# DLRM tower on one core: 135 pair products of the last tile given to GpSimd, and four PSUM banks for one first layer

## The chip, the cores and the metric

The kernel runs on one core of a Trainium2 chip. The metric is the device time of one execution in microseconds (us). Five engines work beside each other: TensorE (PE, with its weight loads shown apart as PEld), VectorE (DVE), ScalarE (ACT), GpSimd (POOL) and SyncE (SP, which here only issues DMAs). They meet at semaphores.

## The reference

For each of 2048 rows, 32 embeddings of 16 numbers are fetched, the dot product of every pair of them is taken (496 pairs), 16 dense numbers are appended, and the 512 numbers go through three layers.

```python
e = jnp.stack([tbl_f[ids[:, f]] for f in range(32)], axis=1)      # 2048 x 32 x 16
row, col = _pair_indices(32)                                       # 496 pairs
z = jnp.sum(e[:, row, :] * e[:, col, :], axis=2)                   # 2048 x 496
h = jnp.concatenate([z, dense_ctx], axis=1)                        # 2048 x 512
h = jnp.maximum(h @ W_top1 + b_top1, 0.0)                          # 512
h = jnp.maximum(h @ W_top2 + b_top2, 0.0)                          # 256
y = h @ W_top3                                                     # 2048 x 1
```

## The kernel before, in words

The 2048 rows are 16 tiles of 128 rows, one row to a partition. Tiles go in pairs ("halves"). Each engine has its own instruction list, written out by hand in one function per engine; within an engine the order is the order of the code, and between engines there are only `wait_ge` and `then_inc` on semaphores. No scheduler moves anything.

For each tile, 15 of the 32 embeddings come from small tables that stand in SBUF: ACT makes one-hot masks, PE multiplies them with the tables (L744), DVE picks and adds (L601, L612). The other 17 are fetched by GpSimd, one indirect DMA each (L338). ACT spreads a tile's embeddings into PSUM and lengthens the row into a ring (L375, L376). DVE then multiplies the row with itself shifted by 1, 2, ... fields (L637, L640) and sums each product over its 16 numbers into `z` (L645). PE turns `z` (L801, through the identity matrix), ACT copies it out as `zT`, and PE runs the first layer (L848, 4 chunks of 128 inputs by 4 groups of 128 outputs), ACT the bias and relu (L413), PE the second layer (L859), ACT its relu (L421), PE the output (L893), ACT the copy of `y` (L427). PE does the layers in "turns": seven turns of two tiles, then tile 14 alone and tile 15 alone. Every turn's first layer puts its four groups `m` into two halves of `mlp_ps` in turn, so that group 2 waits for the relu of group 0, and group 3 for that of group 1.

The last tile (15) has an order of its own, since nothing follows to hide it. GpSimd gathers its fields up to 27 first; ACT spreads these 27 into PSUM and into `first_ring`, which lies in the one-hot buffer of the third table kind, no longer used by then (L384 to L386). In `last_pairs` DVE multiplies the 27 fields among themselves (13 shifts, 351 pairs, L685), sums them in three pieces of 128, 128 and 95 pairs, then does the pairs with the 5 late fields (L696, L701) and sums these in two pieces. So PE can start on `z` by blocks of 128: `end_transpose(q)` turns block q, ACT copies it (L405), and `end_first_layer(q)` (L830) adds that block's share to the four groups of the first layer, which here have a bank each (`end_h1_ps`: two banks of `rows_ps`, two of `late_ps`). Between blocks 1 and 2 PE runs 14 matmuls on zeros whose result is not read (`warm`, L770).

PE's list at the end is

```python
first_layer(len(TURNS) - 2)          # tile 14
second_layer(len(TURNS) - 2, LAST_TILE)
end_transpose(0)
output(len(TURNS) - 2)
end_transpose(1)
end_first_layer(0)
end_first_layer(1)
warm(mlp_ps[:, 0, 0:HALF], WARM_END)
for q in range(2, K1):
    end_transpose(q)
    end_first_layer(q)
last_second_layer()
last_output()
```

Of the kernel before, what the change touches and what calls it, by code (L numbers as in the profile page):

```python
# [6 lines left out]
P = 128  # L7
TILES = 2
SLOTS = 3
SUM_SLOTS = 2  # L10

WARM_END = 14

PE_UNITS = (2, 4, 6)

FIRST_FIELDS = 27
ROUND = float(3 * 2 ** 22)

# [27 lines left out]
def dlrm_tower(nc, kinds, dense, ids, ids_by_half, looked_tables, gathered_tables, consts, w1, w1_last, b1, w2, b2, w3,  # L46
# [17 lines left out]
    LATE_FIELDS = F - FIRST_FIELDS  # L64
    assert K1 == 4 and K2 == 4 and K3 == 2 and PAIRS + ND == K1 * P and F * K1 == P
    assert FIRST_FIELDS % 2 == 1 and LATE_FIELDS % 2 == 1 and LOOKED < FIRST_FIELDS

# [5 lines left out]

    WITHIN = FIRST_FIELDS * (FIRST_FIELDS // 2)
    ACROSS = WITHIN + LATE_FIELDS * FIRST_FIELDS

# [14 lines left out]
    with ExitStack() as ctx:  # L91
# [53 lines left out]

        prod_flat = prod[:, :, :].rearrange("p m n -> p (m n)")
# [25 lines left out]
        end_zT_ps = [emb_ps[:, 0, q * P:(q + 1) * P] for q in range(K1)]  # L174
        end_h1_ps = [rows_ps[0][:, 0:P], rows_ps[1][:, 0:P], late_ps[:, 0, 0:P], late_ps[:, 1, 0:P]]
        assert LAST == 2 and kinds[LAST].fields % 2 == 0 and LAST_TILE % 2 == 1

# [37 lines left out]
        multiplied = sem("multiplied")  # L215
        reduced = sem("reduced")
        transposed = sem("transposed")
        zT_copied = sem("zT_copied")
# [62 lines left out]
        def load_dense(sp, tile):  # L281
# [4 lines left out]
            sp.dma_start(z[:, s, PAIRS:PAIRS + ND], dense[tile * P:(tile + 1) * P, :]).then_inc(dense_loaded[s], 16)  # L286

        @block.sync
        def _(sp):
# [35 lines left out]
        def _(pool):  # L325
            for tile in range(LAST_TILE + 1):
# [8 lines left out]
                for f in range(LOOKED, F):  # L335
                    landed = gathered[s] if tile < LAST_TILE else first_gathered if f < FIRST_FIELDS else late_gathered
                    at = ids_first[:, f:f + 1] if tile == 0 else ids_all[:, tile, f:f + 1]
                    nc.gpsimd.indirect_dma_start(  # L338
                        emb[:, s, f * D:(f + 1) * D], None, gathered_tables[f - LOOKED],
                        bass.IndirectOffsetOnAxis(ap=at, axis=0)).then_inc(landed, 16)  # L340

        @block.scalar
        def _(act):
# [63 lines left out]
            def first_relu(turn, m):  # L407
                cols = TURNS[turn][2]
                act.wait_ge(h1_made, K2 * turn + m + 1)
                if m == 0 and turn:  # L410
                    act.wait_ge(h2_made, K3 * turn)
                source = mlp_ps[:, m % 2, cols] if turn + 1 < len(TURNS) else end_h1_ps[m]
                nc.scalar.activation(h1[:, m, cols], source, ACT.Relu,  # L413
                                     bias=b1_sb[:, m:m + 1]).then_inc(h1_relu, 1)
# [105 lines left out]
        def _(dve):  # L520
# [157 lines left out]
            def last_pairs():  # L678
                tile = before = LAST_TILE
                s, count = tile % SLOTS, FIRST_FIELDS // 2  # L680
                width, first = FIRST_FIELDS * D, emb_ps[:, tile % 2, 0:FIRST_FIELDS * D]
                dve.wait_ge(emb_ready, 2 * tile + 3)
                dve.wait_ge(reduced, before)
                ring = [list(first_ring.ap[0]), [D, count], [1, width]]
                nc.vector.tensor_tensor(  # L685
                    prod_flat[:, 0:WITHIN * D].rearrange("p (r x) -> p r x", r=count),
                    first.unsqueeze(1).to_broadcast([P, count, width]),
                    bass.AP(first_ring.tensor, first_ring.offset + D, ring), ALU.mult).then_inc(multiplied, 1)
                dve.wait_ge(transposed, tile - SUM_SLOTS + 1)
                dve.wait_ge(multiplied, before + 1)  # L690
                reduce(tile, 0, P)
                reduce(tile, P, 2 * P)
                reduce(tile, 2 * P, WITHIN)
# [35 lines left out]
        def _(pe):  # L729
# [35 lines left out]

            def warm(out_ps, times):

                pe.wait_ge(zeros_made, 1)
                for _ in range(times):
                    nc.tensor.matmul(out_ps, zeros[:, 0:P], zeros[:, :], start=True, stop=True)  # L770

            def left(u):
# [42 lines left out]
            def end_transpose(q):  # L815
# [3 lines left out]
                pe.wait_ge(end_copied, q)  # L819
                pe.wait_ge(reduced, LAST_TILE + q + 1 + (q >= 2))  # L820
                pe.wait_ge(dense_loaded[LAST_TILE % SUM_SLOTS], 16 * (LAST_TILE // SUM_SLOTS + 1))
                turned(end_zT_ps[q], LAST_TILE, q).then_inc(end_transposed, 1)

            def end_first_layer(q):
                pe.wait_ge(end_copied, q + 1)
                pe.wait_ge(w1_last_loaded, 16)
                for m in range(K2):
                    if q == 0:
                        pe.wait_ge(masked[min(m, LAST)], LAST_TILE + 1)
                    last = nc.tensor.matmul(end_h1_ps[m], w1_last_sb[:, q, m * P:(m + 1) * P],  # L830
# [5 lines left out]
            def first_layer(turn):  # L836
                tile, count, cols = TURNS[turn]
                pe.wait_ge(zT_copied, tile + count)
                for m in range(K2):
# [7 lines left out]
                    for c in range(K1):  # L847
                        last = nc.tensor.matmul(mlp_ps[:, m % 2, cols], w1_sb[:, c, m * P:(m + 1) * P],  # L848
                                                zT[:, tile // 2 % 2, c, cols], start=(c == 0), stop=(c == K1 - 1))
                    last.then_inc(h1_made, 1)  # L850

            def second_layer(turn, sums):
# [52 lines left out]
            for t in range(LAST_TILE + 1):  # L905
# [9 lines left out]
                elif 3 <= t < LAST_TILE:  # L915
                    second_layer(t // 2 - 1, t)
                    output(t // 2 - 1)
            first_layer(len(TURNS) - 2)
            second_layer(len(TURNS) - 2, LAST_TILE)
# [4 lines left out]
            end_first_layer(1)  # L924
            warm(mlp_ps[:, 0, 0:HALF], WARM_END)
            for q in range(2, K1):
# [82 lines left out]
```

## Time and profile before

| | |
|---|---|
| median of 3 runs | 377.53 us (376.8 to 377.63) |
| the profiled execution | 377.94 us, its span 376.1 us |
| busy share of the span | DVE 94%, PE 81%, PEld 75%, ACT 72%, POOL 69% |
| mean granted TensorE clock | 0.922 of full |

The span runs from the first to the last instruction; the 1.84 us between it and the execution's own time lie outside. Of the busy shares one thing matters for what follows: DVE is busy nearly throughout, and a tile costs it about 20 us (two reductions of 8.41 us stand 20.25 us apart, at 322.93 and 343.18 us). The last 25 us hold the last tile.

### The profile page before, as it was taken

The page shows a single profiled execution, that of the slowest core. Times are in us where ns is not written, and L with a number is a line of the kernel's source. Part 1 is how long each engine was busy: PE and PEld are TensorE (multiplying, and loading weights), DVE is VectorE, ACT ScalarE, POOL GpSimd, SP SyncE. Part 2 cuts the span into 40 slices and gives each one's busy share as a digit, 9 for nine tenths or more (in the row PEclk, how much of TensorE's full clock was granted, in tenths as well). Part 3 has the DMA queues.
Part 4 walks back from the last instruction along what each step waited for, and adds up shares of the span by engine and source line. Part 5 has one row for each costly group of instructions (what it writes and reads, how often), then busy time and mean ns, then how long its engine had stood idle before and what let it go on. Part 6 is the DMA issues. An engine that isn't in the chain of part 4 may idle for free.

```text
span 376.1 us, 8434 instructions
## 1 busy us (share of the span) xinstructions
PE 305.2 (81%) x3583; PEld 280.9 (75%) x3583; DVE 353.0 (94%) x202; ACT 270.1 (72%) x294; POOL 260.0 (69%) x276
## 2 busy tenths in 40 slices
PE   3258982994699959995998879995999599989795
PEld 1116981994699949994998779885989498977684
DVE  4578899999999999999999999999999999999993
ACT  4545598999969989798979896998789701113221
POOL 5787777777777777777777777777777777775000
PEclk9999997699599978999899969996999889999799
DMA  7968011311310022011310031100010110013000
GB/s 184 255 166 277 12 9 9 112 10 8 112 9 9 7 70 53 7 10 8 112 9 11 7 113 9 10 9 7 9 9 8 8 10 7 9 14 113 0 3 1
DMA packets 17903, 16.96 MB, mean 45 GB/s; under 512 B 9964, under 2 KB 15196, under 8 KB 17866
## 3 DMA queue, kind: packets, MB, share of 16 engines
q1 hardware_dynamic: 8883, 14.11, 12.4%
q0 software_dynamic: 8704, 2.25, 7.6%
q8 instruction: 28, 0.46, 0.5%
q10 hardware_dynamic: 279, 0.07, 0.1%
q14 instruction: 9, 0.07, 0.1%
HBM read 16.34 MB, written 0.07 MB: 44 GB/s over the span
## 4 chain that ended last, share of the span: by engine, by line
DVE 48%; issue 35%; PE 9%; ACT 3%; DMA 2%; SPq 1%; DVEq 0%; ACTq 0%
DVE z L645 33%; DVE emb L612 6%; PE late_ps L744 5%; DVE picked L601 3%; DMA prod<-tables 2%; DVE prod L685 2%; PE emb_ps L781 2%; DVE prod L640 2%; ACT hot L357 1%; DVE hot L585 1%; DVE prod L696 1%; ACT hot L349 1%; SPq L298 1%; PE rows_ps L744 1%; PE mlp_ps L871 0%
## 5 line engine op out<-in xcount | busy, mean ns | idle before, releaser
L338 POOL DMA_INDIRECT emb<-table,ids_all x255 | 242.3, 950 | 77.7 <-issue 77.7
L744 PE MATMUL late_ps<-parts,hot 125*128 125x160 bf16 x1920 | 141.1, 237 | 7.6 <-ACT hot L357 7.6
L744 PEld LDWEIGHTS late_ps<-parts,hot 125*128 125x128 bf16 x1920 | 138.4, 100 | 8.3 <-ACT hot L357 7.7
L645 DVE TENSOR_REDUCE z<-prod 128x496 f32<-128x7936 f32 (+4 forms) x20 | 134.9, 6757 | 0.1
L637 DVE TENSOR_TENSOR prod<-emb_ps,emb 128x7680 f32<-128x7680 f32 x15 | 122.4, 8158 | 1.6
L349 ACT ACTIVATE hot<-wide,const 125x1024 bf16<-125x1024 f16 (+2 forms) x94 | 111.5, 1223 | 0.0
L357 ACT ACTIVATE hot<-hot,const 125x2048 bf16<-125x2048 bf16 (+2 forms) x59 | 103.8, 1780 | 0.1
L744 PE MATMUL rows_ps<-parts,hot 125*128 125x64 bf16 (+1 forms) x1056 | 46.4, 216 | 24.5 <-DVE picked L601 24.5
L744 PEld LDWEIGHTS rows_ps<-parts,hot 125*128 125x128 bf16 x1056 | 44.8, 111 | 27.1 <-issue 27.1
L848 PE MATMUL mlp_ps<-zT,w_sb 128*128 128x256 f32 (+1 forms) x256 | 56.3, 383 | 1.4 <-ACT zT L401 1.4
L848 PEld LDWEIGHTS mlp_ps<-zT,w_sb 128*128 128x128 f32 x256 | 48.3, 205 | 7.4 <-ACT zT L401 2.0
L413 ACT ACTIVATE h<-mlp_ps,b_sb 128x256 f32<-128x256 f32 (+1 forms) x32 | 14.7, 458 | 40.4 <-PE mlp_ps L848 40.4
L859 PE MATMUL mlp_ps<-h,w_sb 128*128 128x256 f32 (+1 forms) x128 | 27.7, 370 | 1.0 <-ACT h L413 1.0
L612 DVE TENSOR_REDUCE emb<-picked 128x96 f32<-128x384 f32 (+2 forms) x48 | 28.0, 638 | 0.0
L859 PEld LDWEIGHTS mlp_ps<-h,w_sb 128*128 128x128 f32 x128 | 22.6, 190 | 4.1 <-ACT h L413 1.6
L338 POOL DMA_INDIRECT emb<-table,ids_first x17 | 17.5, 1029 | 7.0 <-issue 4.9
L781 PE MATMUL emb_ps<-prod,ident 125*125 125x400 f32 x12 | 9.6, 904 | 14.0 <-ACT parts L436 14.0
L893 PEld LDWEIGHTS mlp_ps<-w_sb,h 128*128 128x128 f32 x60 | 7.3, 191 | 15.4 <-issue 12.3
L375 ACT COPY emb_ps<-emb 128x512 f32<-128x512 f32 x15 | 8.8, 589 | 13.8 <-DMA emb<-table,ids_all 8.7
L893 PE MATMUL mlp_ps<-w_sb,h 128*128 128x1 f32 x60 | 7.8, 249 | 12.5 <-ACT h L421 12.5
L781 PEld LDWEIGHTS emb_ps<-prod,ident 125*125 125x125 f32 x12 | 3.5, 320 | 17.7 <-issue 17.7
L421 ACT ACTIVATE h<-mlp_ps,b_sb 128x256 f32<-128x256 f32 (+1 forms) x17 | 7.1, 452 | 13.2 <-PE mlp_ps L859 11.7
(68 smaller groups left out, 164.7 us busy)
## 6 DMA issues: line engine op xcount, KB each, us to landing
wide<-numbers_dram SPq DMA_DIRECT2D x7, 960.0 KB, 4.8
emb<-table,ids_all POOLq DMA_INDIRECT x255, 2.4
prod<-tables SPq DMA_DIRECT2D x4, 700.0 KB
w_sb<-w SPq DMA_DIRECT2D x1, 1024.0 KB
parts<-w_last SPq DMA_DIRECT2D x1, 1024.0 KB, 5.4
w_sb<-w SPq DMA_DIRECT2D x1, 512.0 KB
w_sb<-tables SPq DMA_DIRECT2D x1, 350.0 KB
h<-tables SPq DMA_DIRECT2D x1, 336.0 KB
```

What stands on the lines that cost most here:

```text
L338: nc.gpsimd.indirect_dma_start(emb[:, s, f * D:(f + 1) * D], None, gathered_tables[f - LOOKED], bass.IndirectOffsetOnAxis(ap=at, axis=0)). ...
L349: nc.scalar.activation(hot_of(n, half % 2, a), wide_of(n, half % 2), ACT.Abs, bias=const[0:k.rows, k.number + a:k.number + a + 1]).then_in ...
L357: nc.scalar.activation(blocks, blocks, ACT.Relu, bias=const[0:k.rows, 0:1], scale=-1.0).then_inc(hot_made[n], lot.stop - lot.start)
L413: nc.scalar.activation(h1[:, m, cols], source, ACT.Relu, bias=b1_sb[:, m:m + 1]).then_inc(h1_relu, 1)
L612: nc.vector.reduce_sum(emb[:, s, k.first * D:(k.first + k.fields) * D], picked[n][:, :, :], AX_X).then_inc(selected, 1)
L637: nc.vector.tensor_tensor(prod_flat[:, 0:count * F * D].rearrange("p (r x) -> p r x", r=count), here.unsqueeze(1).to_broadcast([P, count, ...
L645: nc.vector.reduce_sum(z[:, tile % SUM_SLOTS, first:end], prod_flat[:, first * D:end * D].rearrange("p (q d) -> p q d", d=D), AX_X).then_i ...
L744: last = nc.tensor.matmul(rows_of(n, f), hot[n][0:k.rows, half % 2, a, f * HALF + i * P:f * HALF + (i + 1) * P], parts[n][0:k.rows, part, ...
L781: nc.tensor.matmul(split_ps(u)[:, b, :], ident[0:rows, 0:rows], unit_of(raw[n], u)[:, b, :], start=True, stop=False)
L848: last = nc.tensor.matmul(mlp_ps[:, m % 2, cols], w1_sb[:, c, m * P:(m + 1) * P], zT[:, tile // 2 % 2, c, cols], start=(c == 0), stop=(c = ...
L859: last = nc.tensor.matmul(mlp_ps[:, m % 2, cols], w2_sb[:, c, m * P:(m + 1) * P], h1[:, c, cols], start=(c == 0), stop=(c == K2 - 1))
L893: last = nc.tensor.matmul(y_ps[:, t:t + 1], h2[:, c, cols.start + t * P:cols.start + (t + 1) * P], w3_sb[:, c:c + 1], start=(c == 0), stop ...
```

## The change

A constant `POOL_DISTANCES = 5` is added. The pairs of the last tile's first 27 fields at shifts 1 to 5 (5 x 27 = 135 pairs) move from DVE to GpSimd, behind its last gather: one product instruction of 135 x 16 numbers into unused room of the same one-hot buffer, and then four additions, each of which adds the upper half of what is left of the 16 numbers to the lower (1080, 540, 270, 135 numbers), the last one into `z`. DVE's product in `last_pairs` keeps 8 shifts, and its first sum 121 pairs. `end_transpose(0)` and `end_transpose(1)` wait for GpSimd's last addition (`pool_reduced`); the counts of `reduced` shift by one. On PE, tile 14's first layer gets a function of its own, with a bank for each of its four groups (`before_h1_ps`), and the 14 matmuls on zeros go.

```diff
+POOL_DISTANCES = 5
+    POOLED = FIRST_FIELDS * POOL_DISTANCES
+        pool_room = hot[LAST][:, 0, 2:, :].rearrange("p a n -> p (a n)").bitcast(F32)
+        pool_sums = [pool_room[:, (2 * D - 2 * n) * POOLED:(2 * D - n) * POOLED].rearrange(
+            "p (q d) -> p q d", d=n) for n in (16, 8, 4, 2)]
+        pool_sums.append(z[:, LAST_TILE % SUM_SLOTS, 0:POOLED].unsqueeze(2))
+        before_h1_ps = [rows_ps[0][:, P:2 * P], rows_ps[1][:, P:2 * P], late_ps[:, 0, P:2 * P], late_ps[:, 1, P:2 * P]]
...
+        def first_shifted(distance, count):
+            return bass.AP(first_ring.tensor, first_ring.offset + distance * D,
+                           [list(first_ring.ap[0]), [D, count], [1, FIRST_FIELDS * D]])
...
+            s = LAST_TILE % SLOTS
+            pool.wait_ge(emb_ready, 2 * LAST_TILE + 3)
+            pool.wait_ge(looked_up[LAST], LAST_TILE + 1)
+            nc.gpsimd.tensor_tensor(
+                pool_sums[0].rearrange("p (r f) d -> p r (f d)", r=POOL_DISTANCES),
+                emb[:, s, 0:FIRST_FIELDS * D].unsqueeze(1).to_broadcast([P, POOL_DISTANCES, FIRST_FIELDS * D]),
+                first_shifted(1, POOL_DISTANCES), ALU.mult).then_inc(pool_multiplied, 1)
+            for i, n in enumerate((8, 4, 2, 1)):
+                held, into = pool_sums[i], pool_sums[i + 1]
+                pool.wait_ge(pool_multiplied, i + 1)
+                if n == 1:
+                    pool.wait_ge(transposed, LAST_TILE - SUM_SLOTS + 1)
+                nc.gpsimd.tensor_tensor(into, held[:, :, 0:n], held[:, :, n:2 * n], ALU.add).then_inc(
+                    pool_multiplied if n > 1 else pool_reduced, 1)
...
-                s, count = tile % SLOTS, FIRST_FIELDS // 2
+                s, count = tile % SLOTS, FIRST_FIELDS // 2 - POOL_DISTANCES
...
-                reduce(tile, 0, P)
-                reduce(tile, P, 2 * P)
+                reduce(tile, POOLED, 2 * P)
                 reduce(tile, 2 * P, WITHIN)
...
-                pe.wait_ge(reduced, LAST_TILE + q + 1 + (q >= 2))
+                if q < 2:
+                    pe.wait_ge(pool_reduced, 1)
+                if q:
+                    pe.wait_ge(reduced, LAST_TILE + q + (q >= 2))
...
+            def first_layer_before():
+                turn = len(TURNS) - 2
+                tile, count, cols = TURNS[turn]
+                pe.wait_ge(zT_copied, tile + count)
+                for m in range(K2):
+                    pe.wait_ge(masked[min(m, LAST)], LAST_TILE + 1)
+                    for c in range(K1):
+                        last = nc.tensor.matmul(before_h1_ps[m], w1_sb[:, c, m * P:(m + 1) * P],
+                                                zT[:, tile // 2 % 2, c, cols], start=(c == 0), stop=(c == K1 - 1))
+                    last.then_inc(h1_made, 1)
+                pe.wait_ge(h2_relu, K3 * turn)
+                pe.wait_ge(y_copied, turn)
...
-            first_layer(len(TURNS) - 2)
+            first_layer_before()
...
-            warm(mlp_ps[:, 0, 0:HALF], WARM_END)
```

GpSimd's list ends, before, with the gathers of the last tile (`emb` rows fetched through `ids_all`; names in brackets are the semaphores waited for):

```order
L338 DMA emb<-table,ids_all 128x16 x16
L338 DMA emb<-table,ids_all 128x16 [waits multiplied]
L338 DMA emb<-table,ids_all 128x16 x16
L91 UNCONDITIONAL_BRANCH
```

and now (`hot` is the room in the one-hot buffer, L356 the old L338):

```order
L356 DMA emb<-table,ids_all 128x16 [waits multiplied]
L356 DMA emb<-table,ids_all 128x16 x16
L364 ISA
L364 TENSOR_TENSOR hot<-emb,hot 128x2160 [waits looked_up2,emb_ready]
L375 TENSOR_TENSOR hot<-hot 128x1080 [waits pool_multiplied]
L375 TENSOR_TENSOR hot<-hot 128x540 [waits pool_multiplied]
L375 TENSOR_TENSOR hot<-hot 128x270 [waits pool_multiplied]
L375 TENSOR_TENSOR z<-hot 128x135 [waits transposed,pool_multiplied]
L93 UNCONDITIONAL_BRANCH
```

DVE's list on the last tile was

```order
L645 TENSOR_REDUCE z<-prod 128x496
L685 TENSOR_TENSOR prod<-emb_ps,hot 128x5616
L645 TENSOR_REDUCE z<-prod 128x128 x2
L645 TENSOR_REDUCE z<-prod 128x95
L696 TENSOR_TENSOR prod<-emb_ps,emb 128x2160
```

and is now (L683 the old L645, L722 the old L685)

```order
L683 TENSOR_REDUCE z<-prod 128x496
L722 TENSOR_TENSOR prod<-emb_ps,hot 128x3456
L683 TENSOR_REDUCE z<-prod 128x121
L683 TENSOR_REDUCE z<-prod 128x95
L732 TENSOR_TENSOR prod<-emb_ps,emb 128x2160
```

One instruction of 2048 numbers is gone, one of 5616 has 3456, and one of 128 sums has 121.

PE's list, from tile 14's first layer to block 2 of the last tile, was

```order
L848 MATMUL mlp_ps<-zT,w_sb 128x128 x16
L859 MATMUL mlp_ps<-h,w_sb 128x128 x8
L801 MATMUL emb_ps<-ident,z 128x128
L893 MATMUL mlp_ps<-w_sb,h 128x1 x2
L801 MATMUL emb_ps<-ident,z 128x128
L830 MATMUL rows_ps<-zT,parts 128x128 x2
L830 MATMUL late_ps<-zT,parts 128x128 x2
L830 MATMUL rows_ps<-zT,parts 128x128 x2
L830 MATMUL late_ps<-zT,parts 128x128 x2
L770 MATMUL mlp_ps<-zeros 128x256 x14
L801 MATMUL emb_ps<-ident,z 128x128
```

and is now (L831 the old L801, L861 the old L830, L906 the old L859)

```order
L892 MATMUL rows_ps<-zT,w_sb 128x128 x8
L892 MATMUL late_ps<-zT,w_sb 128x128 x8
L906 MATMUL mlp_ps<-h,w_sb 128x128 x8
L831 MATMUL emb_ps<-ident,z 128x128
L940 MATMUL mlp_ps<-w_sb,h 128x1 x2
L831 MATMUL emb_ps<-ident,z 128x128
L861 MATMUL rows_ps<-zT,parts 128x128 x2
L861 MATMUL late_ps<-zT,parts 128x128 x2
L861 MATMUL rows_ps<-zT,parts 128x128 x2
L861 MATMUL late_ps<-zT,parts 128x128 x2
L831 MATMUL emb_ps<-ident,z 128x128
```

The work on `z` is in the same order; the 14 matmuls on zeros are gone, and the first layer's 16 matmuls write four banks.

## Rows read from the trace of the kernel before

**Rows 1.** The page: its first line.

```profile
span 376.1 us, 8434 instructions
```

**Rows 2.** Chain that ended last: start, us, engine, tile, line.

```profile
343.27 8.34 DVE z L645
351.70 6.02 DVE prod L685
357.81 6.12 DVE z L645 x3
...
367.10 0.24 issue
367.35 0.32 PE emb_ps L801
...
374.07 0.16 ACT y L427
```

**Rows 3.** Timeline of DVE, tiles 13 and 15: start, us, engine, line, op, tiles, sizes.

```profile
322.93 8.41 DVE L645 TENSOR_REDUCE z<-prod 128x496 f32<-128x7936 f32 x1
...
351.70 6.01 DVE L685 TENSOR_TENSOR prod<-emb_ps,hot 128x5616 f32<-128x5616 f32 x1
357.81 6.12 DVE L645 TENSOR_REDUCE z<-prod 128x128 f32<-128x2048 f32 x3
363.85 2.40 DVE L696 TENSOR_TENSOR prod<-emb_ps,emb 128x2160 f32<-128x2160 f32 x1
366.17 0.31 DVE L701 TENSOR_TENSOR prod<-emb 128x160 f32<-128x160 f32 x1
366.40 2.62 DVE L645 TENSOR_REDUCE z<-prod 128x33 f32<-128x528 f32 x2
```

**Rows 4.** Timeline of PE and its weight loads, 353 to 371 us.

```profile
353.19 6.49 PE L848 MATMUL mlp_ps<-zT,w_sb 128*128 128x128 f32 x32 [0.68 <-ACT zT L401]
...
360.14 2.05 PE L859 MATMUL mlp_ps<-h,w_sb 128*128 128x128 f32 x16 [0.46 <-ACT h L413]
...
361.92 0.14 PEld L801 LDWEIGHTS emb_ps<-ident,z 128*128 128x128 f32 x1
...
365.00 1.52 PEld L770 LDWEIGHTS mlp_ps<-zeros 128*128 128x128 bf16 x14
...
367.32 0.14 PEld L801 LDWEIGHTS emb_ps<-ident,z 128*128 128x128 f32 x1 [0.80 <-DVE prod L701]
...
368.44 0.53 PEld L830 LDWEIGHTS late_ps<-zT,parts 128*128 128x128 f32 x4
...
369.24 0.14 PEld L801 LDWEIGHTS emb_ps<-ident,z 128*128 128x128 f32 x1 [0.27 <-issue]
...
370.92 2.00 PE L871 MATMUL mlp_ps<-h,w_sb 128*128 128x128 f32 x16
```

**Rows 5.** Timeline of ACT: last copy into the ring; two relus of tile 14.

```profile
345.70 0.36 ACT L386 COPY hot<-emb 128x208 f32<-128x208 f32 x1
...
358.71 0.37 ACT L413 ACTIVATE h<-mlp_ps,b_sb 128x128 f32<-128x128 f32 x1 [1.34 <-PE mlp_ps L848]
359.72 0.37 ACT L413 ACTIVATE h<-mlp_ps,b_sb 128x128 f32<-128x128 f32 x1 [0.64 <-PE mlp_ps L848]
```

**Rows 6.** Windows: length, then PE, PEld, DVE, ACT, POOL busy; granted clock, DMA, GB/s.

```profile
350.00:352.00 2.00, 0.70 (x7) 0.62 (x7) 1.90 (x2) 0.28 (x2) 0.00 (x0) 0.99 0.00 0
...
354.00:356.00 2.00, 2.00 (x11) 2.00 (x11) 2.00 (x1) 0.37 (x1) 0.00 (x0) 0.50 0.00 0
...
358.00:360.00 2.00, 1.68 (x12) 1.49 (x10) 2.00 (x1) 0.65 (x2) 0.00 (x0) 0.80 0.05 12
```

**Rows 7.** Timeline of POOL: the last gather.

```profile
344.06 0.94 POOL L338 DMA_INDIRECT emb<-table,ids_all  x1 [0.30 <-issue]
```

**Rows 8.** Timeline of ACT: the load of its function table.

```profile
0.75 1.28 ACT L451 ACT_TABLE_LOAD   x1 [0.75 <-PEq L953]
```

**Rows 9.** DMA issues: tiles, engine, count, KB, median us to landing.

```profile
parts<-w_last SPq DMA_DIRECT2D x1, 1024.0 KB, 5.4
```

More of the change, by code:

```diff
@@ L10 @@
 SUM_SLOTS = 2
-WARM_END = 14
 PE_UNITS = (2, 4, 6)
 FIRST_FIELDS = 27
+POOL_DISTANCES = 5
 ROUND = float(3 * 2 ** 22)
@@ L65, in dlrm_tower @@
     assert K1 == 4 and K2 == 4 and K3 == 2 and PAIRS + ND == K1 * P and F * K1 == P
+    assert P <= FIRST_FIELDS * POOL_DISTANCES < 2 * P
     assert FIRST_FIELDS % 2 == 1 and LATE_FIELDS % 2 == 1 and LOOKED < FIRST_FIELDS
@@ L144, in dlrm_tower @@
             :, 0:(FIRST_FIELDS + FIRST_FIELDS // 2) * D]
+        pool_room = hot[LAST][:, 0, 2:, :].rearrange("p a n -> p (a n)").bitcast(F32)
+        pool_sums = [pool_room[:, (2 * D - 2 * n) * POOLED:(2 * D - n) * POOLED].rearrange(
+            "p (q d) -> p q d", d=n) for n in (16, 8, 4, 2)]
+        pool_sums.append(z[:, LAST_TILE % SUM_SLOTS, 0:POOLED].unsqueeze(2))
+        assert D == 16
         prod_flat = prod[:, :, :].rearrange("p m n -> p (m n)")
@@ L216, in dlrm_tower @@
         reduced = sem("reduced")
+        pool_multiplied = sem("pool_multiplied")
+        pool_reduced = sem("pool_reduced")
         transposed = sem("transposed")
@@ L411, in first_relu @@
                     act.wait_ge(h2_made, K3 * turn)
-                source = mlp_ps[:, m % 2, cols] if turn + 1 < len(TURNS) else end_h1_ps[m]
+                source = mlp_ps[:, m % 2, cols]
+                if turn >= len(TURNS) - 2:
+                    source = (before_h1_ps, end_h1_ps)[turn - len(TURNS) + 2][m]
                 nc.scalar.activation(h1[:, m, cols], source, ACT.Relu,
@@ L683, in last_pairs @@
                 dve.wait_ge(reduced, before)
-                ring = [list(first_ring.ap[0]), [D, count], [1, width]]
                 nc.vector.tensor_tensor(
-                    prod_flat[:, 0:WITHIN * D].rearrange("p (r x) -> p r x", r=count),
-                    first.unsqueeze(1).to_broadcast([P, count, width]),
-                    bass.AP(first_ring.tensor, first_ring.offset + D, ring), ALU.mult).then_inc(multiplied, 1)
+                    prod_flat[:, POOLED * D:WITHIN * D].rearrange("p (r x) -> p r x", r=count),
+                    first.unsqueeze(1).to_broadcast([P, count, width]), first_shifted(POOL_DISTANCES + 1, count),
+                    ALU.mult).then_inc(multiplied, 1)
                 dve.wait_ge(transposed, tile - SUM_SLOTS + 1)
                 dve.wait_ge(multiplied, before + 1)
-                reduce(tile, 0, P)
-                reduce(tile, P, 2 * P)
+                reduce(tile, POOLED, 2 * P)
                 reduce(tile, 2 * P, WITHIN)
@@ L764, in spread_numbers @@
                     last.then_inc(numbers_spread, 1)
[L766 to L770, printed above, removed]
             def left(u):
@@ L827, in end_first_layer @@
                 for m in range(K2):
-                    if q == 0:
-                        pe.wait_ge(masked[min(m, LAST)], LAST_TILE + 1)
                     last = nc.tensor.matmul(end_h1_ps[m], w1_last_sb[:, q, m * P:(m + 1) * P],
```

## The prediction

> **What bounds the kernel now.** I read the page first [rows 1]: the profiled execution took 377.94 us, 376.1 of them its span, so 1.84 us lie around it. Then the chain that ended last, from its end backward [rows 2]: the output copy at 374.07, before it PE, and from 367.35 back without a break DVE, through tile 15's sums and products to tile 14's reduction, which ends at 351.61. The reader is to see that the last tile's 15 us on DVE stand in the chain whole, and that PE enters it only at 367.35. Then PE's timeline over the same stretch [rows 4], which the chain doesn't show: PE has work of its own from 353.19 (tile 14's layers, then blocks 0 and 1 of tile 15). At 365.00 it begins the matmuls on zeros, and at 367.32 it turns block 2, 0.22 after DVE's sum ended at 367.10. So PE is 2.32 us ahead of DVE there. That is the most that a faster DVE can give before PE's own list is the bound. Last the windows [rows 6]: PE's granted clock is 0.99 in 350 to 352, 0.50 (1.2 GHz) in 354 to 356, and 0.80 over 358 to 360, where it returns to 2.4 GHz; before it fell, PE was busy 0.70 of 2 us. The relus of tile 14 give the price: they follow a group of 8 matmul passes each, 1.34 + 0.37 = 1.71 us apart at the low level, 0.64 + 0.37 = 1.01 at the high one [rows 5], so 8 passes at the low level cost 0.70 more.
>
> **DVE's share.** The product took 6.01 us for 5616 numbers, 1.07 ns each [rows 3]; 3456 remain, 3.70 us, so 2.31 go. The three sums took 6.12 us for the same 5616 numbers, 1.09 each; 3456 remain in two instructions, 3.77 us, so 2.35 go. Together 4.66. The late pairs behind them are unchanged and move forward. Block 2's sum would end at 367.10 - 4.66 = 362.44, and the last sum, which ended at 366.40 + 2.62 = 369.02, at 364.36.
>
> **What is late next: PE.** Nothing in PE's list up to block 1 gets shorter. Turning block 2 needs DVE at 362.44 and PE at 365.00, so it moves from 367.32 to 365.00: 2.32 us. Block 3 was turned at 369.24, 0.22 after DVE's end and 0.27 after PE's loads ahead of it ended (368.44 + 0.53 = 368.97) [rows 4]. DVE is now done at 364.36, before PE is, so up to 0.27 goes too; I take 0.2 for a little gap that stays. Behind that the same passes and relus follow as before. Sum 2.5 us.
>
> **The four banks.** I cost them at nothing. Group 2 waited for group 0's relu; but the relus sit idle 1.34 us each for PE at the low level [rows 5], so PE never waited for one. At the high level a group is 1.01 us and a relu 0.37, so none would wait either. The waits on the former turn stand later in the list and can only wait less. The new waits on tile 15's table look-ups are met: ACT's copies of that tile, which come after them, end at 346.06.
>
> **The matmuls on zeros.** Their loads end at 366.52 [rows 4], before block 2 came; taking them out frees nothing. What they did for the clock is covered by block 2 following at once. If that cover is gone (PE waits instead), the remaining passes run at the low level; blocks 0 to 3 have 32, the second layer 16, the output 4, so 52 of them cost up to 52 / 8 x 0.70 = 4.5 us.
>
> **GpSimd's share.** Block 0 is turned at 361.92 [rows 4], and now waits for GpSimd's last addition. GpSimd's last gather ends at 345.00 [rows 7]; its operands are there at 345.70 + 0.36 = 346.06 [rows 5]. Nothing is queued behind its five instructions. Neither its arithmetic nor its code load shows in this trace. Arithmetic: 2160 + 1080 + 540 + 270 + 135 = 4185 numbers. Below, at DVE's product rate, 4.5 us. Above, at the rate of DVE's short product with both operands in SBUF (0.31 us for 160, 1.94 ns each [rows 3]), 8.1 us, and for each of the five a gather's whole cycle, 0.94 + 0.30 [rows 7], 14.3 us in all. I take the rate of the short product, nearest in kind, with the 0.30 gap of a gather per instruction: 9.6 us. The load: below nothing; above the 5.4 us that the largest single transfer of the last stretch took to land, 1 MB [rows 9]; I take 1.28, the only row of an engine that loads functions [rows 8]. So GpSimd starts at 346.28 and ends at 355.9, 6.0 us ahead of 361.92. With the load at its upper end it is 360.0, with the arithmetic at its upper end 360.6, both still in time; with both, 345.00 + 5.4 + 14.3 = 364.7, 2.8 too late.
>
> The Trainium skill, GPSIMD Engine Reference, section Performance versus the Vector engine, gives 4497 ns for an addition of 2048 fp32 numbers, twice VectorE's 2293; by it the five would take an estimated 9.2 us. Its section Instruction dispatch says that the first call into freshly loaded code pays about 5.95 us which no instruction of the profile shows; by it GpSimd would end near 345.00 + 5.95 + 9.2 = 360.2, an estimate, and the sum stays as it is, with the reserve down from 6.0 to 1.8. No run here shows either figure.
>
> **The forecast.** 377.94 - 2.5 = 375.4 for an execution like the profiled one. The median of three, 377.53, lies 0.41 below it, which would make 375.0; I say 375.2. Its own range is 374.2 to 376.2, since the low-clock stretch need not end at the same place each time: 8 passes more or fewer at the low level are 0.70.
>
> **Rivals.**
> A. The low-clock stretch is missing or short in the changed kernel. Three of tile 14's four groups ran slowly, 3 x 0.70 = 2.1 us; PE would reach block 2 at 362.9, and DVE's sum, at 362.44 + 0.22 = 362.66, is ready. Block 3 then has both at about 364.6. The gain is 367.32 - 362.9 + 0.2 = 4.6, the time 373.1. For it: the whole of DVE's 4.66 is then used. Against it: up to 353.19 PE does the same as before, so its clock should fall alike [rows 6].
> B. GpSimd ends too late, the case for slower. The place is the turning of block 0; each us after 361.92 costs one, at 364.4 the gain is gone, and from there the kernel is slower. At the upper bounds (364.7) it is +0.3; PE then has idled some 2.5 us, more than the stretch after which its clock fell, and with no zeros to fill it half of the 52 passes at the low level add 2.3: 380.1. For it: a code load that nothing covers, and rates that no row has shown. Against it: the reserve of 6.0 us at the values taken.
> C. GpSimd's reads hold DVE. From 346.28 to 351.61 GpSimd works beside tile 14's reduction, on which PE and DVE both wait; a stretch of it by 2.5 us undoes the gain, by 4 makes 379.0. For it: GpSimd never read SBUF for arithmetic in this trace. Against it: tile 13's reduction, with gathers beside it throughout, took 8.41 us [rows 3], and tile 14's, with two of them, 8.34 in the chain [rows 2].
> The Trainium skill, SBUF — State Buffer, section Who interferes with whom, says that a VectorE instruction with at most one SBUF input does not contend with GpSimd, one with two does. By it only the 0.31 us product of the late fields could be held here, and the sum stays. No run here shows it yet.
> D. The change doesn't do what it says, because PE, which becomes the bound, is slower itself: the low clock stretches over 24 to 32 passes more, 2.1 to 2.8 us, and the time is 377.5. Against it: the clock was back by 360 while PE was no busier than it will be.
>
> **How the numbers follow.** Chances: forecast 0.53; A 0.09; B 0.30, of which 0.05 with a part of the gain left (376.5), 0.09 within no change, 0.16 slower; C 0.04, of which 0.03 slower; D 0.04. A measurement of this kernel can tell 0.2%, 0.75 us, from no change. Faster: 0.53 + 0.09 + 0.05 = 0.67. Within 0.2%: 0.09 + 0.01 + 0.04 = 0.14. Slower: 0.16 + 0.03 = 0.19. The range, 373.0 to 379.4, reaches down to A, which DVE's 4.66 bounds, and up to where B leaves out only its worst part.
>
> **What would show it.** In the changed profile: DVE's L722 at 3.7 us and its last sum ending near 364.4; GpSimd's last addition before 361.9; block 2 turned at about 365.0, directly behind block 1's matmuls, and the chain of waits running through PE from tile 14's transposition instead of through DVE. A gap on PE ahead of block 0, released by GpSimd, would show B; tile 14's reduction longer than 8.41 us, C; a granted clock of 1.00 throughout 352 to 359, A. The forecast is wrong if GpSimd's first product starts later than about 352.

## The result, and the profile after

The changed kernel took 373.26 us (median of 4 runs, 371.01 to 375.03) against 377.54 for the one before (4 runs, 376.8 to 377.63): ratio 0.990, interval 0.9868 to 0.9933, a gain of about 1%. It lies on the side forecast and 1.9 us below the point 375.2: 4.3 us were gained where 2.3 were forecast. It lies inside the range, but only 0.3 above its lower end, 373.0, and between two pairs of runs, 375.0 twice, 371.0 and 371.5. Two later sets of six runs gave 372.62 (370.9 to 375.14; ratio 0.9883, 0.9847 to 0.9919) and 372.24 (371.21 to 373.67; 0.9895, 0.9867 to 0.9924), both below that end, beside 376.82 and 376.11 for the kernel before. So it is in part luck that the first median fell inside; the gain, 3.9 to 4.3 us in the three sets, held. The 16 runs of the changed kernel are spread over 4.2 us.

The profiled execution took 375.03 us, its span 373.2. First its chain of waits from tile 14's reduction on (start, us, engine, tile, line), to be laid beside [rows 2]:

```profile
342.74 8.34 DVE z L683
351.13 0.82 PE mlp_ps L831 x4
351.97 0.59 ACT zT L437
352.61 3.79 PE rows_ps L892 x16
356.40 2.78 PE late_ps L892 x16
...
364.48 0.45 PE late_ps L861 x4
365.07 0.28 ACT zT L441
365.39 0.71 PE rows_ps L861 x4
...
371.16 0.16 ACT y L465
```

DVE's products and sums of the last tile, which made up 15 us of it before, are gone from the chain. It leaves DVE where tile 14's reduction ends and runs through PE and the engines that PE waits for. Next the timeline of DVE, against [rows 3]:

```profile
342.67 8.41 DVE L683 TENSOR_REDUCE z<-prod 128x496 f32<-128x7936 f32 x1
351.18 3.76 DVE L722 TENSOR_TENSOR prod<-emb_ps,hot 128x3456 f32<-128x3456 f32 x1
355.04 3.81 DVE L683 TENSOR_REDUCE z<-prod 128x121 f32<-128x1936 f32 x2
358.76 2.40 DVE L732 TENSOR_TENSOR prod<-emb_ps,emb 128x2160 f32<-128x2160 f32 x1
361.08 0.32 DVE L737 TENSOR_TENSOR prod<-emb 128x160 f32<-128x160 f32 x1
361.31 2.62 DVE L683 TENSOR_REDUCE z<-prod 128x33 f32<-128x528 f32 x2
```

The product takes 3.76 us where it took 6.01, and the sums 3.81 where they took 6.12. Tile 14's reduction, beside GpSimd's arithmetic throughout, takes the 8.41 us that it took without it; the late pairs, which come after that arithmetic, also take what they took. DVE is done 12.85 us after tile 14's reduction (363.93 less 351.08); before it was 17.43. The timeline of all engines, of it GpSimd's rows and ACT's last copy into the ring ([rows 5] and [rows 7] are the copy and the last gather before; the rest had no row there), and the groups of two of the additions (shape, busy us, mean ns, idle before):

```profile
343.50 0.94 POOL L356 DMA_INDIRECT emb<-table,ids_all  x1 [0.30 <-issue]
...
345.17 0.36 ACT L422 COPY hot<-emb 128x208 f32<-128x208 f32 x1
345.62 4.79 POOL L364 TENSOR_TENSOR hot<-emb,hot 128x2160 f32<-128x2160 f32 x1 [1.18 <-ACT hot L422]
...
350.49 4.58 POOL L375 TENSOR_TENSOR hot<-hot 128x1080 f32<-128x1080 f32 x3
...
355.14 0.41 POOL L375 TENSOR_TENSOR z<-hot 128x135 f32<-128x135 f32 x1
```

```profile
L375 POOL TENSOR_TENSOR hot<-hot 128x1080 f32<-128x1080 f32 x1 | 2.5, 2452 | 0.1
L375 POOL TENSOR_TENSOR hot<-hot 128x540 f32<-128x540 f32 x1 | 1.3, 1332 | 0.1
```

The product starts 0.09 us after ACT's copy, its operand, is done (345.17 + 0.36 = 345.53), and the last addition ends at 355.55: 9.93 us of arithmetic, with 0.1 us gaps. PE's weight loads show when the blocks are turned, against [rows 4]:

```profile
361.57 0.14 PEld L831 LDWEIGHTS emb_ps<-ident,z 128*128 128x128 f32 x1
...
364.20 0.53 PEld L861 LDWEIGHTS late_ps<-zT,parts 128*128 128x128 f32 x4
364.65 0.14 PEld L831 LDWEIGHTS emb_ps<-ident,z 128*128 128x128 f32 x1
...
366.27 0.14 PEld L831 LDWEIGHTS emb_ps<-ident,z 128*128 128x128 f32 x1
```

Block 0 comes 6.0 us after GpSimd has ended, block 2 directly behind block 1's loads. From tile 14's reduction to the end of the span are 22.1 us; before they were 376.1 - 351.59 = 24.5. So 2.4 us come from the change, and the other 0.5 of this span's 2.9 lie ahead of the reduction, which the change doesn't touch.

### The profile page after: what moved, and what is told of

Its sections match the earlier page's. It is cut to its first block, busy times and chain, and to the rows that moved or that the text cites. A ratio compares the mean times of both kernels' runs of the same rounds, so it can differ in the third digit from the quotient of the medians.

```text
span 373.2 us, 8414 instructions
## 1 busy us (share of the span) xinstructions
PE 303.4 (81%) x3569; PEld 279.6 (75%) x3569; DVE 348.6 (93%) x201; ACT 270.0 (72%) x294; POOL 269.0 (72%) x281
## 4 chain that ended last, share of the span: by engine, by line
DVE 45%; issue 36%; PE 13%; ACT 4%; DMA 1%; SPq 0%; DVEq 0%; ACTq 0%
DVE z L683 31%; DVE emb L650 6%; PE late_ps L780 5%; DVE picked L639 3%; PE emb_ps L811 2%; DVE prod L678 2%; DMA ident<-identity 1%; ACT hot L393 1%; DVE hot L623 1%; PE rows_ps L892 1%; ACT parts L478 1%; PE late_ps L892 1%; PE rows_ps L861 1%; ACT parts L474 1%; ACT hot L385 1%
## 5 line engine op out<-in xcount | busy, mean ns | idle before, releaser
L356 POOL DMA_INDIRECT emb<-table,ids_all x255 | 241.5, 947 | 77.7 <-issue 77.7
L683 DVE TENSOR_REDUCE z<-prod 128x496 f32<-128x7936 f32 (+4 forms) x19 | 132.5, 6984 | 0.1
L879 PE MATMUL mlp_ps<-zT,w_sb 128*128 128x256 f32 x224 | 49.8, 381 | 0.7 <-ACT zT L437 0.7
L879 PEld LDWEIGHTS mlp_ps<-zT,w_sb 128*128 128x128 f32 x224 | 42.0, 190 | 6.3 <-ACT zT L437 0.9
L451 ACT ACTIVATE h<-mlp_ps,b_sb 128x256 f32<-128x256 f32 x28 | 13.2, 470 | 35.1 <-PE mlp_ps L879 35.1
L906 PE MATMUL mlp_ps<-h,w_sb 128*128 128x256 f32 (+1 forms) x128 | 27.7, 369 | 1.2 <-ACT h L451 1.2
L906 PEld LDWEIGHTS mlp_ps<-h,w_sb 128*128 128x128 f32 x128 | 22.6, 190 | 4.3 <-ACT h L451 1.0
L356 POOL DMA_INDIRECT emb<-table,ids_first x17 | 17.7, 1040 | 7.1 <-issue 4.9
L459 ACT ACTIVATE h<-mlp_ps,b_sb 128x256 f32<-128x256 f32 (+1 forms) x17 | 7.1, 451 | 13.4 <-PE mlp_ps L906 12.0
L639 DVE TENSOR_TENSOR picked<-rows_ps,mask 128x384 f32<-128x384 f32 (+1 forms) x32 | 16.4, 554 | 0.0
```

The lines of the kernel that those rows point to most:

```text
L356: nc.gpsimd.indirect_dma_start(emb[:, s, f * D:(f + 1) * D], None, gathered_tables[f - LOOKED], bass.IndirectOffsetOnAxis(ap=at, axis=0)). ...
L639: nc.vector.tensor_tensor(picked[n][:, :, :].rearrange("p (b f d) a -> p b f d a", b=banks, d=D), held[:, :, 0:fields * D * k.inner].rearr ...
L683: nc.vector.reduce_sum(z[:, tile % SUM_SLOTS, first:end], prod_flat[:, first * D:end * D].rearrange("p (q d) -> p q d", d=D), AX_X).then_i ...
L906: last = nc.tensor.matmul(mlp_ps[:, m % 2, cols], w2_sb[:, c, m * P:(m + 1) * P], h1[:, c, cols], start=(c == 0), stop=(c == K2 - 1))
```

## The clock, and what tells executions apart

Two more profiles of the same kernel were taken (e1 and e9 below), with spans of 371.8 and 370.1 us. The windows 354 to 356 of the three (length, then PE, PEld, DVE, ACT, POOL busy, granted clock), the profile above first, then e1, then e9, each against [rows 6]:

```profile
354.00:356.00 2.00, 2.00 (x12) 2.00 (x11) 1.90 (x2) 0.37 (x1) 1.40 (x3) 0.50 0.00 0
```

```profile
354.00:356.00 2.00, 2.00 (x12) 2.00 (x12) 1.90 (x2) 0.42 (x2) 1.73 (x3) 0.55 0.01 4
```

```profile
354.00:356.00 2.00, 1.62 (x15) 1.43 (x13) 1.90 (x2) 0.95 (x3) 1.84 (x3) 1.00 0.02 4
```

The clock is at 1.2 GHz nearly throughout tile 14's first layer in the first, goes back to 2.4 GHz during that window in e1, and in e9 is at 2.4 GHz throughout that layer. The layer, from its first matmul to the start of its last relu, takes 6.6, 5.5 and 3.9 us, and the stretch from tile 14's reduction to the end 22.1, 21.0 and 19.9. So of the 3.1 us by which the first of these spans exceeds the last, 2.2 lie behind the reduction and 0.9 ahead of it. PE's timeline tells the executions apart ahead of it; e1 first, then e9:

```profile
350.89 0.66 PE L831 MATMUL mlp_ps<-ident,z 128*128 128x128 f32 x4 [1.29 <-DVE z L683]
352.23 3.68 PE L892 MATMUL rows_ps<-zT,w_sb 128*128 128x128 f32 x16 [0.68 <-ACT zT L437]
```

```profile
349.59 1.02 PE L940 MATMUL mlp_ps<-w_sb,h 128*128 128x1 f32 x8 [0.66 <-ACT h L459]
350.47 0.63 PE L831 MATMUL mlp_ps<-ident,z 128*128 128x128 f32 x4
351.78 2.05 PE L892 MATMUL rows_ps<-zT,w_sb 128*128 128x128 f32 x16 [0.68 <-ACT zT L437]
```

In e1 PE waits 1.29 us for DVE ahead of tile 14's transposition; in e9 DVE's reduction ended at 350.16, while PE was still at turn 6's output, and there is no such wait. The two go together over all 13 profiles: in the seven where PE waits there for DVE, 1.2 to 3.0 us (the kernel before, the changed one, e1, e2, e6, e10, e11), the clock falls to 0.50 behind it; in the six where it doesn't (e3, e4, e5, e7, e9, and e8, which waits 1.0 us for a relu) it stays up through that layer. That the wait is the cause isn't shown by this: in e5 PE waits 1.27 us ahead of block 1, and the granted clock stays at 1.00 until 364.

It is PE, and not DVE, that comes at another time. In e6 (below), whose list on PE is that of the changed kernel, the same reduction ends at 350.16 as well, but PE was there 1.6 us sooner, and waited. Timelines of PE and of DVE, and the windows 338 to 340, e6 first, then e9:

```profile
335.86 7.17 PE L882 MATMUL mlp_ps<-zT,w_sb 128*128 128x256 f32 x32 [0.67 <-ACT zT L440]
347.98 1.02 PE L943 MATMUL mlp_ps<-w_sb,h 128*128 128x1 f32 x8 [0.66 <-ACT h L462]
350.22 0.66 PE L834 MATMUL mlp_ps<-ident,z 128*128 128x128 f32 x4 [1.22 <-DVE z L686]
...
341.75 8.41 DVE L686 TENSOR_REDUCE z<-prod 128x496 f32<-128x7936 f32 x1
...
338.00:340.00 2.00, 2.00 (x11) 1.77 (x10) 2.00 (x5) 0.75 (x2) 1.70 (x2) 1.00 0.99 385
```

```profile
335.78 8.86 PE L879 MATMUL mlp_ps<-zT,w_sb 128*128 128x256 f32 x32 [0.68 <-ACT zT L437]
...
341.75 8.41 DVE L683 TENSOR_REDUCE z<-prod 128x496 f32<-128x7936 f32 x1
...
338.00:340.00 2.00, 2.00 (x6) 1.59 (x5) 2.00 (x5) 0.47 (x1) 1.39 (x3) 0.50 1.04 404
```

In e9 the stretch at 1.2 GHz came one turn earlier. Turn 6's first layer took 8.86 us instead of 7.17, so that PE reached turn 6's output late, while DVE's reduction was still running: there the slow passes cost nothing. In e6 and in the first profile they fall behind that reduction. e4 and e7 are like e9 (8.86 us each). In e3, e5 and e8 PE was late as well, with turn 6's layer at 7.17; there, and in e4, it had waited about 5.7 us for a relu of turn 5, in the other nine 2.0 to 2.8. Why the low clock falls in one place or the other is open: from 319 to 336 us PE's lists in e6 and e9 run within 0.1 us of each other.

DVE itself ends that reduction at 349.15 to 351.59 us in these profiles. The 0.9 us between the first profile and e9 are there at tile 7 already (209.28 and 208.37); they lie ahead of the change and weren't followed. With DVE's longer list a clock that stays up gives nothing: in e5, which keeps that list and whose layer ran at 2.4 GHz, block 2 was turned 15.7 us after the reduction (365.79 less 350.08), as in the kernel before (367.32 less 351.59).

## The experiments

Each ran six times (e4 five, e5 twelve) beside the kernel before, whose median was 376.82 beside e1 to e4, 376.81 beside e5 to e8 and 376.11 beside e9 to e11. Medians (lowest to highest) and ratios with their intervals:

| run | median us | ratio to before |
|---|---|---|
| e1, changed kernel | 372.62 (370.9 to 375.14) | 0.9883 (0.9847 to 0.9919) |
| e2, two banks | 372.97 (371.19 to 374.74) | 0.9889 (0.9859 to 0.992) |
| e3, GpSimd's part alone | 373.05 (371.94 to 376.32) | 0.9909 (0.9874 to 0.9943) |
| e4, zeros ahead of and behind the transposition | 372.28 (372.02 to 372.33) | 0.9874 (0.9852 to 0.9895) |
| e5, no GpSimd part | 378.59 (376.47 to 380.06) | 1.0041 (1.0018 to 1.0063) |
| e6, GpSimd late | 380.61 (379.69 to 381.39) | 1.0093 (1.0065 to 1.0121) |
| e7, hidden zeros | 372.37 (371.72 to 373.36) | 0.9876 (0.9849 to 0.9903) |
| e8, output behind | 371.37 (370.67 to 373.45) | 0.9858 (0.9827 to 0.989) |
| e9, changed kernel | 372.24 (371.21 to 373.67) | 0.9895 (0.9867 to 0.9924) |
| e10, e8 again | 372.96 (370.53 to 374.64) | 0.9893 (0.986 to 0.9925) |
| e11, e8 with zeros | 373.58 (373.12 to 373.94) | 0.9928 (0.9903 to 0.9952) |

**e1, e9: the changed kernel again.** No edit.

> The changed kernel unaltered; four executions of it took 375.03, 375.02, 371.01 and 371.50 us, two apart from two by 3.8. Theory clock: in the shorter ones tile 14's layers run at 2.4 GHz; then PE reaches block 2 about 2.1 us sooner, DVE's sums bind it at about 2.4, and the stretch from the end of tile 14's reduction to the end of the span is 19.7 to 20.1 us instead of the 22.1 of the profiled execution; what is left of the 3.8 (1.4 or more) has to be found ahead of that reduction. Rival, the start: that stretch is 22.1 us in a shorter execution too, and all 3.8 lie ahead of tile 14's reduction. Time expected: 371 to 375, ratio to before 0.983 to 0.994.

> The changed kernel once more, to stand beside e10 and e11 on one chip. Theory (its times spread with the place of the low-clock stretch and with the time at which DVE starts): 371 to 375 again, median 372 to 373.5.

The clock theory's 19.7 to 20.1 us for a shorter execution is e9's 19.9, whose layer ran at 2.4 GHz throughout; e1's own profile came out between, at 21.0. Ahead of the reduction 0.9 us were found between the profiles, not 1.4 or more. How the 4.2 us over all 16 runs divide isn't known, since three were profiled. e9's median fell where expected.

**e2: the banks undone.**

```diff
-                if turn >= len(TURNS) - 2:
-                    source = (before_h1_ps, end_h1_ps)[turn - len(TURNS) + 2][m]
+                if turn == len(TURNS) - 1:
+                    source = end_h1_ps[m]
...
-            first_layer_before()
+            first_layer(len(TURNS) - 2)
```

> The changed kernel with tile 14's first layer back in two banks in turn, and the zeros still gone. Theory (PE's list is the bound, the banks cost and give nothing): same as e1 within 0.4 us, its stretch from tile 14's reduction to the end 22.1 us where the clock falls as in the profiled execution. Rival (the banks free PE): 0.5 to 2 us slower than e1, with gaps on PE ahead of groups 2 and 3 that ACT's relus end.

The theory held: 0.35 us on e1, well inside the spread, and no gap on PE inside the layer, 5.47 us against e1's 5.46 at like clocks. At 2.4 GHz it is the same: e3, with two banks, ran it in 3.84 us, and e9, with four, from 351.78 to 355.62, as well 3.84. Neither level shows any worth of the four banks.

**e3: GpSimd's pairs alone.** e2's edit, and the zeros:

```diff
-            first_layer_before()
+            first_layer(len(TURNS) - 2)
...
+            warm(mlp_ps[:, 0, 0:HALF], 14)
```

> GpSimd's 135 pairs alone: two banks, and the 14 matmuls on zeros kept where they were. Theory (PE is the bound there): the zeros, which cost nothing before, now stand in PE's path with the 1.5 us of their loads, so e2 plus 1.5, a gain of about 1 us on before. Rival (DVE still the bound at block 2): same as e2, the zeros end before block 2 is ready.

Its trace shows the zeros in PE's path (1.5 us from 360.67, while block 2's sum is done by 360.3), as the theory had it; but the medians of e2 and e3 are 0.08 us apart, not 1.5. With the spread of both, whether their removal pays here by itself is not settled. GpSimd's part alone brings most of the gain, 0.9% of 1.2%, or all of it: the intervals overlap. Here the reserve was small too: the last gather ended 2.8 us later than in the first profile (347.27), GpSimd ended at 357.32, and block 0 was turned at 357.55.

**e4: zeros where PE waits ahead of tile 14's layer.**

```diff
                         output(t // 2 - 1)
+                        pe.wait_ge(multiplied, LAST_TILE)
+                        warm(emb_ps[:, 0, 0:HALF], 10)
...
                     transpose(t - 1)
+                if t == LAST_TILE:
+                    warm(emb_ps[:, 0, 0:HALF], 5)
```

> The changed kernel with 10 matmuls on zeros behind turn 6's output and 5 behind tile 14's transposition, where PE waits for DVE and for ACT's copy and its clock falls. Theory clock (PE's list is the bound because its clock falls there): granted clock 1.00 in 352 to 358, tile 14's first layer 3.5 to 4.0 us instead of 6.6, the stretch from tile 14's reduction to the end 19.7 to 20.3 us instead of 22.1, and no more executions 3.8 us apart: 371 to 372.8 in all. Rival (the clock is not what decides): no change against e1, or slower by up to 0.5 us where a zero matmul is under way when the transposition comes.

In its profile the clock was at 1.00 in that layer, which took 3.84 us, and its five runs lie within 0.31 us where those of the changed kernel spread over 4.2: the theory's point. That the zeros held the clock isn't shown, though: in this profile the low stretch had come at 336 to 340, as in e9, and DVE's reduction ended at 349.30, so that PE had no wait to fill. It went through the zeros (350.20 to 351.29) before it could turn tile 14, and the stretch was not 19.7 to 20.3 us but 21.2. The median is 0.34 below e1's, well inside the spread.

**e5: all but GpSimd's part.** The kernel before with the lines `first_layer_before()` in, and

```diff
-            warm(mlp_ps[:, 0, 0:HALF], WARM_END)
```

> The kernel before with the other two parts of the change alone: four banks for tile 14's first layer, and no matmuls on zeros; DVE keeps all pairs. Theory (DVE is the bound to block 2, so nothing on PE ahead of it counts): same as before within 0.2%, block 2 still turned 0.2 us behind DVE's sum, and its granted clock at 1.00 to the end. Rival (the zeros hold the clock over the 2.3 us in which PE waits for DVE): the clock falls to 0.50 behind block 2 and the time is 0.7 to 2.5 us longer.

The rival was right: 0.41% slower, some 1.5 us. PE waits 2.7 us for DVE ahead of block 2, and the windows (columns as above) show the clock fall behind that:

```profile
364.00:366.00 2.00, 0.18 (x1) 0.14 (x1) 2.00 (x4) 0.00 (x0) 0.00 (x0) 1.00 0.00 0
366.00:368.00 2.00, 1.65 (x10) 1.30 (x9) 1.50 (x1) 0.27 (x1) 0.00 (x0) 0.81 0.00 0
368.00:370.00 2.00, 1.64 (x8) 1.45 (x8) 0.13 (x1) 0.63 (x2) 0.00 (x0) 0.50 0.00 0
```

The kernel before, with the zeros in that wait, kept 1.00 there. So they did their work before, and can go only together with the wait. (The four banks, the other part of this edit, showed no effect in e2.)

**e6: GpSimd late.**

```diff
-            nc.gpsimd.tensor_tensor(pool_sums[0]..., ALU.mult).then_inc(pool_multiplied, 1)
+            for again in range(3):
+                if again:
+                    pool.wait_ge(pool_multiplied, again)
+                nc.gpsimd.tensor_tensor(pool_sums[0]..., ALU.mult).then_inc(pool_multiplied, 1)
...
-                pool.wait_ge(pool_multiplied, i + 1)
+                pool.wait_ge(pool_multiplied, i + 3)
```

> The changed kernel with GpSimd's product made three times over, two products of 4.8 us and their gaps more: GpSimd ends about 9.8 us later, at 365 to 366, and block 0, turned at 361.6 and 360.1 in the two profiles of the changed kernel, waits for it. Theory (the reserve ahead of block 0 is 4 to 6 us there, and each us beyond it costs one): 4 to 5.5 us on e1, so 376.5 to 378, and up to 2.3 more if the clock falls to 0.50 while PE waits. Rival (block 0 is not what the rest waits for): under 1 us on e1. Beside it: DVE's product of the late fields, the one DVE instruction with both operands in SBUF, now runs beside GpSimd's arithmetic. By the Trainium skill, SBUF — State Buffer, section Who interferes with whom, it contends with GpSimd's reads; it would take clearly longer than 0.32 us, while the products and sums with one operand in SBUF keep their times.

8.0 us on e1: the theory's 4 to 5.5 and its clock term together, and 0.2 above the upper end of their sum. GpSimd ends at 364.92, PE's timeline shows the wait, and the window behind it the clock:

```profile
365.18 0.45 PE L834 MATMUL emb_ps<-ident,z 128*128 128x128 f32 x1 [5.49 <-POOL z L378]
```

```profile
366.00:368.00 2.00, 2.00 (x11) 2.00 (x11) 0.00 (x0) 0.33 (x2) 0.00 (x0) 0.50 0.03 8
```

That is rival B of the prediction, brought about. DVE's product of the late fields, timeline of the same run:

```profile
357.86 2.40 DVE L735 TENSOR_TENSOR prod<-emb_ps,emb 128x2160 f32<-128x2160 f32 x1
360.17 2.33 DVE L740 TENSOR_TENSOR prod<-emb 128x160 f32<-128x160 f32 x1
```

It took 2.33 us for 0.32, and ended at 362.50, just after the addition that GpSimd had begun at 359.88 (2.44 us) did, at 362.32. The product before it, with one operand in PSUM, ran beside GpSimd's third product at its usual 2.40. This is what the Trainium skill, SBUF — State Buffer, section Who interferes with whom, says of VectorE instructions with two and with one SBUF input.

**e7: zeros only beside other waits.** The 5 behind the transposition as in e4, and

```diff
                         second_layer(t // 2 - 1, t)
+                        pe.wait_ge(multiplied, LAST_TILE)
+                        warm(emb_ps[:, 0, 0:HALF], 5)
                         output(t // 2 - 1)
```

> The changed kernel with 5 matmuls on zeros ahead of turn 6's output, where PE waits 0.7 us for a relu, and 5 behind tile 14's transposition, where it waits 0.7 us for ACT's copy: in both places they should stand beside a wait and cost nothing, unlike the 10 of e4 ahead of the transposition. Theory clock: clock at 1.00 more often in 350 to 358, the longest times of e1 (373.5 to 375.1) gone, median 371 to 372.2. Rival: the 1.3 us wait ahead of the transposition, which stays empty, is enough to let the clock fall; then times spread as in e1, 371 to 375.

No run above 373.36 and a median of 372.37, near what was expected; but in its profile the low stretch came in turn 6's first layer, as in e9, and PE had no wait for DVE (whose reduction ended at 350.10), so whether these zeros hold the clock in the other case wasn't seen.

**e8, e10: turn 6's output behind tile 14's transposition.**

```diff
                         second_layer(t // 2 - 1, t)
-                        output(t // 2 - 1)
+                        pe.wait_ge(h2_relu, K3 * (t // 2))
...
+            output(len(TURNS) - 3)
             first_layer_before()
```

and on ACT `copy_y` of that turn behind `copy_sums(14)`.

> The changed kernel with turn 6's output moved behind tile 14's transposition on PE, and ACT's copy of it behind ACT's copy of tile 14's sums, so that no zeros are needed to fill PE's wait for that copy, and the transposition need not wait for the output where DVE is early. Theory: where DVE is late the output of 1.0 us fills the 0.7 us gap and costs 0.3 to 0.4; where DVE is early the transposition comes up to 1 us sooner; median 371.5 to 372.6. Rival (clock): the wait ahead of the transposition grows to 2.3 us, the clock falls more often, and the median is 0.5 to 1.5 us above e1.

> e8 once more: turn 6's output behind tile 14's transposition. Theory (no wait for the output where DVE is early, and work in the wait for ACT's copy): 0.7 to 1.5 us below e9. Rival (chance among runs that spread by 4 us): the same as e9 within 0.4 us.

e8 was the shortest of all, by 1.25 us on e1; in the next set the same kernel was 0.7 longer than the changed one (e9). Both cases of the expectation are seen: in e8's profile DVE's reduction had ended at 349.15 when PE turned tile 14 at 349.24, behind a relu; in e10's it ended at 350.33, PE waited 3.0 us, and the clock was at 0.50 for most of the layer. The gain of e8 isn't shown.

**e11: e10 with zeros in that wait.**

```diff
                         second_layer(t // 2 - 1, t)
+                        pe.wait_ge(multiplied, LAST_TILE)
+                        warm(emb_ps[:, 0, 0:HALF], 8)
```

> e10 with 8 matmuls on zeros behind turn 6's second layer, where PE waits for the relu ahead of the transposition (1.0 us in e8's profile). Theory clock: they stand beside that wait, the low level comes seldom, the slowest times go, median 370.7 to 371.5, at or below e10. Rival (clock high enough without): same median as e10, or 0.2 to 0.4 above it where the zeros outlast the wait.

Wrong: its median is 0.6 us above e10's. The zeros filled 1.0 us, a wait of 2.15 stayed, and the clock fell all the same. No version tried is shown to beat the changed kernel.

## Why the prediction was right, point by point

- **DVE's 4.66 us.** 4.58 by the two timelines (17.43 less 12.85). Right.
- **PE late next.** Block 2 was to move to 365.00; it was turned at 364.65, in an execution whose reduction ended 0.51 sooner, so 13.57 us after it for 13.41 predicted. The gain from the reduction on was 2.4 us for 2.5.
- **The four banks at nothing.** No run shows otherwise (e2, e3 and e9).
- **The zeros.** The text said that their cover is that block 2 follows at once, and that a wait in its place would cost the clock. In the first profile block 2 did follow at once, and the clock was at 1.00 from 360 on; in e5 and e6 PE waited and the clock fell.
- **GpSimd's 9.6 us of arithmetic** was 9.93. At 4.79 us for 2160 numbers it runs at 2.2 ns each, which agrees with the rate of the Trainium skill, GPSIMD Engine Reference, section Performance versus the Vector engine. **Its code load**, taken at 1.28 us, shows as nothing: the product began 0.09 us after its operands were there, and in e1, where these came first, 0.10 after the last gather ended. The 5.95 us of that page's section Instruction dispatch is not seen in any run here.
- **The reserve ahead of block 0.** 6.0 us predicted and 6.0 found, in part since two errors nearly cancel: the arithmetic was 0.3 longer, and the load, which cost nothing, had moved the start by 0.2. And it isn't a constant of the kernel: with the clock high and a late last gather it was 0.2 (e3), so more pairs on GpSimd would be late there.
- **Rivals B, C and D** didn't come: GpSimd was in time for block 0 in every profile but e6's, whose edit made it late; the reduction took 8.41 us beside its arithmetic; and the low stretch was as long as before, a little earlier (a granted clock of 0.87 in 350 to 352 and 0.92 in 358 to 360, before 0.99 and 0.80).
- **The point, 375.2, was 1.9 us too long, and the step that was wrong is the one against rival A**: "up to 353.19 PE does the same as before, so its clock should fall alike". In the profiled execution it did, and there the sum held. But with the same list PE's clock doesn't fall in the same place in every execution: in e9 it fell in turn 6's first layer, where DVE covers it, and not in tile 14's. One profile had shown one case and I took it for the rule. In e9 rival A, given a chance of 0.09, happened in full. Its timelines of DVE and of PE's loads:

```profile
360.40 2.62 DVE L683 TENSOR_REDUCE z<-prod 128x33 f32<-128x528 f32 x2
```

```profile
361.32 0.14 PEld L831 LDWEIGHTS emb_ps<-ident,z 128*128 128x128 f32 x1
...
363.24 0.14 PEld L831 LDWEIGHTS emb_ps<-ident,z 128*128 128x128 f32 x1 [0.27 <-issue]
```

  DVE ends at 363.02, and block 3 follows 0.22 behind it, as it did before the change [rows 4]: DVE binds again, and the stretch from the reduction on is 24.5 - 19.9 = 4.6 us shorter, the figure worked out for A. The gain by medians, 3.9 to 4.3 us in the three sets, lies between the two cases, nearer to A's 4.6 than to the 2.5 of the sum. How often each case comes isn't known.

## What to carry to other kernels

Shortening one engine's list gives what the next engine's list leaves over, and that is read from the second engine's timeline, not from the chain: here 2.4 us of 4.6 in one execution, all of it in another. When the bound moves to PE, slow passes that another engine's list used to cover can move into the time. Where the low clock falls differs from execution to execution of one kernel, and one profile shows one case; price both cases and give each a real chance. Matmuls on zeros belong to the wait that they fill: taking them out while the wait stayed cost 0.4% (e5), and where it had gone they stood in PE's path in a profile (e3), though no median shows what that costs.

## What the runs showed of the hardware beyond this

A request to load GpSimd's library ahead of its first arithmetic cost no time that could be seen (two rows of 37 ns in the trace, `MODIFY_POOL_CONFIG` at 344.4 and 344.5 us), with 272 indirect DMAs issued from the same engine before it. And a short DVE product with both operands in SBUF that began 0.29 us into a GpSimd addition ended only 0.18 us after it, and took seven times its usual length (e6, seen once).
